# A four-layer graph network kernel: another order for its first three groups, a last group in two halves, and two shifts made by GpSimd

### What is the reference?

```python
for layer in (attention, graph_isomorphism, graph_convolution, gated_recurrent):
    h = relu(layernorm(x))                     # (x - mean) / sqrt(var + 1e-5)
    x = x + layer(h, adj)
# attention (4 heads of 32):
#   hW = h @ W; e = leaky_relu(a1.hW[i] + a2.hW[j], 0.2); e = where(adj > 0, e, -9e15)
#   out = softmax(e) @ hW
# graph_isomorphism: relu(((1 + eps) * h + adj @ h) @ W1 + b1) @ W2 + b2
# graph_convolution: adj @ (h @ W) + b
# gated_recurrent, 5 steps:
#   m = (adj != 0).T @ (h @ weight[l]); h = gru_cell(m, h, w_ih, w_hh, b_ih, b_hh)
# result: x + h * nodemask
```

### Which lines change?

The slots 2 to 5 get orders of their own: ScalarE exponentiates before it keeps `hT` and `hW`; VectorE keeps `e_parts` before the attended rows and makes the last of the four subtractions of the row maximum in two groups; TensorE makes the scores of three graphs before the last mask, turns `adj` a slot earlier, and in slot 4 masks and scores before the second layer's products. The fused weights of the recurrent layer are made in slots 3 to 7 and not 3 and 4, their maxima in slots 5 to 13. The last group of the recurrent layer is mixed, turned, finished and stored in two halves of two graphs, with the sum on VectorE and not on GpSimd; the three groups before it are turned and finished at other places of their queues. `shift_of` moves from VectorE to GpSimd, as two operations. The diff, cut to its core:

```diff
# gpsimd
+        def shift_of(group, n):
+            pool.wait_ge(rstd_ready[n], group.count)
+            pool.tensor_tensor(shift[n][:, :], mean_var[n][:, :, 0], rstd[n][:, :], ALU.mult).then_inc(mean_scaled[n], 1)
+            pool.wait_ge(mean_scaled[n], group.count)
+            pool.tensor_tensor(shift[n][:, :], zero_tile[:, :], shift[n][:, :], ALU.subtract).then_inc(shift_ready[n], 1)
         def slot(at, number):
-            if at(4):
+            if number == 4:
+                shift_of(at(4), 1)
+            if number == 5:
+                shift_of(at(4), 1)
+            if at(4) and number > 4:
                 add_self(at(4))
+            if number == 4:
+                centre(at(1), 0)
...
+            if at(5):
+                shift_of(at(5), 2)
             if at(4):
                 bias(at(4), 0, t["b2"])
...
                 less_max(at(2), 2)
+            if at(2) and number > 3:
                 less_max(at(2), 3)
-            if at(0) and number > 0:
+            if at(0) and number > 0 and number < 3:
                 centre(at(0), 0)
+            if at(0) and number > 3:
+                centre(at(0), 0)
+            if at(3) and number > 4:
+                shift_of(at(3), 1)
# tensor
-        def scores(group):
+        def scores(group, first=0, end=GROUP):
...
+            if number == 3:
+                scores(at(2), 0, GROUP - 1)
+            if at(2) and number > 2:
                 mask(at(2), 3)
...
-            if number == 3:
-                turn_adj(at(3))
+            if number == 2:
+                turn_adj(at(2))
...
-                gru.fuse(pe, 0)
-                gru.fuse(pe, 1)
-                gru.fuse(pe, 2)
+                turn_y0(at(1))
+                gru.turn(pe, 2)
+                gru.fuse(pe, 0)
...
+            if number == 5:
+                pe.wait_ge(hid_ready[1], 2)
+                gru.fuse(pe, 3)
# scalar
-            if number == 2:
+            if number == 3:
                 keep_hT(at(1))
-                gru.keep(act, 0)
...
             if at(2):
                 exponential(at(2), 0)
+            if number == 2:
+                keep_hT(at(1))
...
             if at(2):
                 exponential(at(2), 1)
+            if number == 2:
+                keep_adjT(at(2))
             if number == 3:
-                gru.keep_fused(act, 2)
+                keep_hW(at(2))
+            if number == 5:
+                gru.keep_fused(act, 3)
+            if number == 6:
+                gru.keep_fused(act, 4)
# vector
-        def shift_of(group, n):
-            dve.wait_ge(rstd_ready[n], group.count)
-            v.scalar_tensor_tensor(shift[n][:, :], mean_var[n][:, :, 0], -1.0, rstd[n][:, :], ALU.mult, ALU.mult)\
-                .then_inc(shift_ready[n], 1)
+        def less_last(group):
+            g = GROUP - 1
+            dve.wait_ge(max_done, group.graph_count(g))
+            v.tensor_tensor(prob[:, g, :, :], prob[:, g, :, :],
+                            top[:, g, :].unsqueeze(2).to_broadcast([128, HEADS, NODES]),
+                            ALU.subtract).then_inc(last_shifted, 1)
...
+            if number == 2:
+                keep_e_lo(at(2))
+            if number == 3:
+                keep_e_lo(at(2))
             if at(3):
                 keep_attended(at(3))
                 keep_sums(at(3))
# the recurrent layer's end, vector
+        def last_mix(two):
+            ...
+            for k in range(2):
+                cols = slice(k * half * NODES, (k + 1) * half * NODES)
+                v.tensor_tensor(r[two.s][:, cols], r[two.s][:, cols], zc[two.s][:, cols], ALU.mult).then_inc(half_mixed, 1)
+                dve.wait_ge(half_mixed, k + 1)
+                v.tensor_tensor(t["h0T"][:, bass.ds(two.graph + k * half, half), :],
+                                r[two.s][:, cols].rearrange("p (g n) -> p g n", g=half),
+                                zh[two.s][:, cols].rearrange("p (g n) -> p g n", g=half), ALU.add).then_inc(half_ready, 1)
+        def last_finish():
+            last, half = last_ended(), GROUP // 2
+            for k, bank in enumerate(HALF_BANKS):
+                dve.wait_ge(half_back, k + 1)
+                for g in range(half):
...
-            if ended is not None and ended.count > GROUPS - STREAMS:
-                finish(ended)
+            if j == SLOTS * ROUNDS + STREAMS - 1:
+                last_finish()
```

More of the change, by code:

```diff
@@ L243, in keep @@
         elif lot == 2:
-            last = a.copy(self.gf[:, GRU_STEPS, :], bank[:, 0:384])
+            last = a.copy(self.gf[:, GRU_STEPS, :], P[:, B_EDGE, 0:384])
         else:
@@ L477 @@
 LAYERS = range(4)
+SHARED = 2
 class FirstTiles:
@@ L503, in __init__ @@
         self.half_tile = one("half_tile", [128, GROUP])
+        self.zero_tile = one("zero_tile", [128, GROUP])
         self.x_attended = ctx.enter_context(nc.semaphore("x_attended"))
@@ L559, in first_layers @@
     shift_ready = {n: sem(f"shift_ready{n}") for n in (1, 2)}
+    mean_scaled = {n: sem(f"mean_scaled{n}") for n in (1, 2)}
     y_ready = [sem(f"y_ready{n}") for n in LAYERS]
@@ L857, in mask @@
                gone[group.odd][:, g, :].unsqueeze(1).to_broadcast([128, HEADS, NODES]), True, False)
-        def scores(group):
+        def scores(group, first=0, end=GROUP):
             pe.wait_ge(e_lo, group.count)
-            for g in range(GROUP):
+            for g in range(first, end):
                 rows = slice(g * ROWS, (g + 1) * ROWS)
@@ L966, in slot @@
                 sum_up(at(3))
+            if number == 4:
+                turn_attended(at(3))
+                turn_sums(at(3))
+                pe.wait_ge(gru.layers_loaded, gru.all_layers_loaded)
+                pe.wait_ge(gru.fused_kept, 1)
+            if number == 6:
+                pe.wait_ge(gru.fused_kept, 4)
+            if number == 7:
+                pe.wait_ge(gru.fused_kept, 5)
+            if number == 8:
+                pe.wait_ge(gru.kept, 4)
+            if number == 12:
+                pe.wait_ge(gru.maxed, 9)
+            if number == 13:
+                pe.wait_ge(gru.link, 2)
+            if at(4) and number > 4:
+                neighbours(at(4), 0, B_SUM, adjT1[at(4).odd], adjT1_ready,
+                           (hid_ready[1], at(4).before(1)), (z_ready[0], at(4).before(1)))
+            if at(3) and number < 4:
+                turn_attended(at(3))
+                turn_sums(at(3))
+            if at(3) and number > 4:
+                turn_attended(at(3))
+                turn_sums(at(3))
             if number == 3:
                 gru.turn(pe, 1)
[L969 to L982, removed]
             if at(2) and number > 2:
@@ L985, in slot @@
                 mask(at(2), 1)
-            if number == 3:
-                gru.turn(pe, 2)
-            if at(4):
+            if number == 4:
+                neighbours(at(4), 0, B_SUM, adjT1[at(4).odd], adjT1_ready)
+            if at(4) and number > 4:
                 hidden(at(4), 0, B_TURN,
@@ L998, in slot @@
                 pe.wait_ge(score_weights.picks, 2)
-            if at(2):
+                scores(at(2), 0, GROUP)
+            if number == 3:
+                scores(at(2), GROUP - 1, GROUP)
+            if at(2) and number > 3:
                 scores(at(2))
@@ L1038, in slot @@
                 turn_prob(at(2), 1)
-            if number == 3:
-                gru.fuse(pe, 3)
-            if at(1) and number > 3:
+            if number == 4:
+                gru.fuse(pe, 1)
+                out_0(at(4))
+            if number == 2:
+                gru.turn(pe, 0)
+            if at(1) and number > 4:
                 turn_y0(at(1))
@@ L1045, in slot @@
                 turn_prob(at(2), 3)
+            if number == 4:
+                turn_y0(at(1))
+                gru.fuse(pe, 2)
             if number == 1:
@@ L1135, in exponential @@
         def exponential(group, g):
-            act.wait_ge(shifted, group.graph_count(g))
+            if g == GROUP - 1 and group.number < SHARED:
+                act.wait_ge(last_shifted, group.count)
+            else:
+                act.wait_ge(shifted, group.graph_count(g) - min(group.number, SHARED))
             a.activation(prob[:, g, :, :], prob[:, g, :, :], ACT.Exp, scale=t["gates_b"][:, E_UNSCALE:E_UNSCALE + 1])\
@@ L1154, in slot @@
                 score_weights.pick_rows(act)
-            if at(3) and number > 3:
+            if at(3) and number > 4:
                 keep_hW(at(3))
@@ L1158, in slot @@
                 keep_probT(at(3), 2)
+            if number == 5:
+                rstd_of(at(4), 1)
+                keep_hT(at(2))
+                gru.keep_fused(act, 2)
             if number == 4:
-                gru.keep_fused(act, 3)
+                gru.keep(act, 2)
+                gru.keep_fused(act, 0)
                 act.wait_ge(gru.layers_loaded, gru.all_layers_loaded)
@@ L1169, in slot @@
                 keep_e(at(2))
+            if number == 3:
+                gru.keep(act, 0)
```

(159 more changed lines are left out.)

70 lines of the change are left out of this document (40 added, 30 removed).

### What does the profiler show before the change?

One profiled execution on the slowest core, in us unless ns is written; L12 is line 12 of the kernel. 1 busy time (PEld: TensorE's weight loads), 2 busy tenths in 40 slices (PEclk: granted clock), 3 DMA queues, 4 the chain that ended last, 5 costly groups with the idle time before them and its releaser, 6 DMA issues. The chain is left out here.

```text
span 634.4 us, 14614 instructions
## 1 busy us (share of the span) xinstructions
PE 607.7 (96%) x5070; PEld 387.2 (61%) x5070; DVE 525.4 (83%) x1312; ACT 553.2 (87%) x1042; POOL 402.3 (63%) x361
## 2 busy tenths in 40 slices
PE   5899999999999999999999999999999999999994
PEld 3567778788888887556545455555555555554552
DVE  6678898988888888889979888888788787787875
ACT  4688899999999999787988888898988889888883
POOL 3456777778877877367577656555565655555564
PEclk9999999999999999999999999999999999999998
DMA  8101011111100000224322324334243423335332
GB/s 182 49 4 54 18 48 32 52 40 33 52 20 18 19 19 1 51 51 62 57 50 51 67 51 85 71 78 80 56 83 67 84 56 80 67 68 84 70 81 67
DMA packets 113643, 35.79 MB, mean 56 GB/s; under 512 B 86625, under 2 KB 113570, under 8 KB 113570
## 3 DMA queue, kind: packets, MB, share of 16 engines
q1 hardware_dynamic: 113424, 34.79, 26.4%
q10 hardware_dynamic: 146, 0.07, 0.0%
HBM read 9.67 MB, written 4.19 MB: 22 GB/s over the span
## 5 line engine op out<-in xcount | busy, mean ns | idle before, releaser
L53 PE MATMUL psum<-h_parts,gru_w 128*128 128x512 f16 x720 | 182.5, 379 | 1.0 <-DVE r L1792 0.8
L53 PE MATMUL psum<-t_parts,gru_w 128*128 128x512 f16 x720 | 181.5, 379 | 0.0
L1751 POOL TENSOR_TENSOR h0T<-r,zh 128x512 f32<-128x512 f32 x80 | 101.6, 1270 | 107.2 <-DVE r L1788 107.1
L1745 POOL TENSOR_TENSOR zh<-z,h0T 128x512 f32<-128x512 f32 x80 | 103.9, 1299 | 34.2 <-ACT z L1720 33.8
L53 PEld LDWEIGHTS psum<-h_parts,gru_w 128*128 128x128 f16 x720 | 69.8, 98 | 82.7 <-DVE r L1792 4.2
L53 PEld LDWEIGHTS psum<-t_parts,gru_w 128*128 128x128 f16 x720 | 66.8, 98 | 66.5 <-DVE t_parts L1775 1.7
L1633 DVE TENSOR_TENSOR h_parts<-h0T,h_parts 128x512 f16<-128x512 f32 x80 | 65.1, 813 | 38.9 <-ACT h_parts L1620 38.7
L1717 ACT CAST t_parts<-psum 128x512 f16<-128x512 f32 x80 | 46.8, 585 | 35.8 <-PE psum L53 35.8
L720 POOL TENSOR_TENSOR prob<-prob,row_max 128x512 f32<-128x512 f32 x64 | 64.5, 1040 | 10.9 <-DVE row_max L1327 10.4
L1775 DVE TENSOR_TENSOR t_parts<-psum,t_parts 128x512 f16<-128x512 f32 x80 | 55.1, 689 | 18.9 <-ACT t_parts L1717 16.6
L1720 ACT ACTIVATE z<-psum,gates_b 128x512 f32<-128x512 f32 x80 | 62.2, 778 | 5.7 <-PE psum L53 0.9
(11 more groups left out here) (148 smaller groups left out, 1126.1 us busy)
## 6 DMA issues: line engine op xcount, KB each, us to landing
x_all<-in_x SPq DMA_DIRECT2D x16, 256.0 KB, 3.8
adj<-in_adj SPq DMA_DIRECT2D x16, 256.0 KB, 3.0
out_x<-y SPq DMA_DIRECT2D x14, 256.0 KB, 2.5
h_nodes<-h_parts SPq DMA_TRANSPOSE x80, 3.1
out_x<-zT SPq DMA_DIRECT2D x2, 256.0 KB, 2.3
gw<-in_L_gnn_weight SPq DMA_DIRECT2D x1, 320.0 KB, 5.4
W<-in_L_gnn_W SPq DMA_DIRECT2D x2, 128.0 KB, 3.1
wi<-in_L_gnn_w_ih SPq DMA_DIRECT2D x1, 192.0 KB, 5.5
```

Source lines behind the costliest of these rows:

```text
L53: return nc.tensor.matmul(out, lhsT, rhs, start=start, stop=stop)
L1745: pool.tensor_tensor(by_graph(zh[now.s][:, :]), by_graph(z[now.s][:, :]), state(now), ALU.mult)\
L1751: pool.tensor_tensor(state(now), by_graph(r[now.s][:, :]), by_graph(zh[now.s][:, :]), ALU.add)\
```

### What were the times without the change?

| | before |
|---|---|
| time, median of 3 runs | 635.74 us |
| the profiled execution's own time | 636.28 us |
| its span in the profile | 634.4 us |
| TensorE matmul busy | 607.7 us (96%) |
| ScalarE busy | 553.2 us (87%) |
| VectorE busy | 525.4 us (83%) |
| GpSimd busy | 402.3 us (63%) |
| granted TensorE clock, mean | 0.995 |

### What happened to the run time?

The kernel needs nearly the same time, 0.23% less.

| | before | after |
|---|---|---|
| time, median of 19 runs | 635.74 us | 634.34 us |
| lowest to highest | 634.36 to 637.10 us | 633.81 to 634.58 us |
| ratio, 95% interval | | 0.9977 (0.9969 to 0.9984) |
| profiled execution's own time | 636.28 us | 634.49 us |
| its span | 634.4 us | 632.6 us |

A forecast was written before the change was run, and what follows sets the result against it. ScalarE was taken as the limit between the start-up and the recurrent layer. The terms summed as 635.7 - 4.5 (start-up) + 1.5 (shifts) - 0.6 (end) = 632.1 us, range 627.5 to 637.0 us.

The forecast's parts named there:

- The start-up: First groups: their own order takes away ScalarE idle time, shortening the start-up by an estimated 5 us, counted as 4.5.
- The shifts: Steady slots: GpSimd's shift comes a quarter microsecond late for ScalarE, up to 3 us over about 12 slots, counted as 1.5.
- The end: Last group: halves on VectorE overlapping the transposes replace GpSimd's 1.26 us addition and 1.12 us of VectorE; gain about 0.6 us.
- The other side: Both normalisations: GpSimd delays ScalarE half a microsecond twice per slot, some 12 us; start-up wins only 4; 643 us.

### Why was the prediction right about the side and wrong about the size?

The main cause of the measured 1.4 us is two gains, and a part of the change that does not pay. The other places and halves at the end, put alone into the kernel before, win 1.0 us (634.50 against 635.48). The shifts on GpSimd, alone, win 1.4 us (634.08 against 635.48), and 2.2 us within the change (634.34 against 636.58 with the shifts back on VectorE). The own order of the first groups, which was to bring nearly everything, brings nothing: with the shifts on VectorE it costs 2.1 us (636.58 for own order and end, 634.50 for the end alone), and in the full change 1.0 us is missing from the sum of the other two parts (1.0 and 1.4 won alone, 1.4 together).

That the side came out right is in part luck. With the start-up's term at nothing, the forecast's other two terms give 635.7 + 1.5 - 0.6 = 636.6 us, slower than before; the kernel came out faster because the shifts won time where they were counted as a cost, and the end won more than counted.

**The start-up, counted as 4.5 us of gain: this step failed.** The forecast said rightly that time is won only where ScalarE's idle time is taken away, and then summed the steps by which the activations of the second and third groups would come earlier. They did: the third group's came 4.43 us earlier, close to the number. But at the fourth group the lead was 1.43 us. (Set beside an execution of the same old start-up whose first products were as fast as the change's, and counted from the first group's activations, the two leads are 3.4 and 0.4 us.) From the second group's activations to the third's ScalarE was busy 10.45 instead of 12.45 us, and from there to the fourth's 15.37 instead of 13.70 us: the attention's work had overtaken the second layer's work and the fused weights, and the same engine had to do it a slot later. The delayed second-layer output also held up VectorE's moments of the next group, so that GpSimd's centring waited 4.87 us and ScalarE stood 1.36 us for a shift queued behind it.

Over the stretch from 13.2 to 57.5 us ScalarE was idle 9.84 us before and 9.21 us after, 0.6 us less; that is what should have been counted, not the advance of a milestone. Even the 0.6 us is not safely the order's. With only the end's places changed, so with the start-up of the kernel before, the same stretch of another profiled execution has 8.88 us of idle time.

**The shifts, counted as 1.5 us of cost: the sign was wrong.** The forecast was that a shift made by GpSimd behind its centring would come late for ScalarE in each slot. The small wait was there, 0.18 us in a steady slot where a quarter was said. What the forecast left out is what the shift suffered on VectorE. In the kernel before, a shift that began at 82.45 us, while GpSimd was in a 1.28 us addition begun at 82.14, took 1.00 us instead of 0.15 and ended as the addition did, and ScalarE stood for 1.01 us. The forecast read one steady slot, in which the shift began at 128.97 and found GpSimd about to end, and took it for all. The profiled execution of the kernel before has four waits of 0.86 to 1.01 us for that shift between 51 and 115 us, three of them by this collision. Moving GpSimd's addition ahead of the centring, with the shift left on VectorE, won 1.5 us (633.43 against 634.96), and in the kernel with the own order 4.5 us (632.13 against 636.58; 3.9 against the kernel before beside each). Each collision gone was expected to shorten its slot by 1.2 us, 4.8 and 6.0 us in all; in the traces the slots became 2.5 us shorter in the first kernel and 3.8 us in the second, about 0.8 us for each true collision. Why the median of the first moved by 1.5 us only is not settled; its times fall in two clumps (632.18 to 633.46 and 634.81 to 635.18 us).

The Trainium skill, page "SBUF — State Buffer", section "SBUF: two separate sides", says that VectorE and GpSimd share a pair of ports as an exclusive lock held for the whole instruction, also when a VectorE operation has two SBUF inputs and GpSimd's reads SBUF. By that rule the shift must wait for the addition to end, and the trace agrees: it ends at 83.45 us, the addition at 83.42.

**The end, counted as 0.6 us of gain:** the direction was right and the size small; measured 1.0 us by the medians and 1.3 us by the trace's last 28 us. The term counted only the halves. The places in the queues bring about half of it: with the transposes of the last four groups behind the gate products on TensorE, the three before the last finished a slot later on VectorE, and the last group whole, the trace wins 0.7 us there.

**The other side,** GpSimd making ScalarE wait half a microsecond twice in each slot, did not come: after 60 us ScalarE waits for GpSimd's shift 3.7 us in all, and 4.2 us for VectorE's before.

That the own order's 2.1 us of cost with the shifts on VectorE is the collisions alone is shown in part: its trace has five waits of 1.00 us after the start-up where the kernel before has three, and with the addition moved the cost is gone by the medians (632.13 against 633.43 us, the end alone being worth 1.0), though not in the two traces, where 0.9 us is left of it. That the order steers slots into the collision by making VectorE a little later (it puts a maximum of 0.54 us into each of the slots 5 to 10) is argued, not shown. Its later slots are not free either. With the shifts on GpSimd, counted from the activations of slot 2, the own order's lead at those of slot 9 is 1.1 us over the kernel with the shifts on GpSimd alone, and from there to those of slot 14 it takes 75.59 us against 74.17; with the addition moved the lead is 1.0 us and the same five slots take 75.84 us against 73.68. The lead is spent there. The last two maxima of the fused weights and the steps from them to the weights' scale stand in slots 9 to 13 now, and the two slots behind them are as short as without the own order (14.83 and 14.84 us with the shifts on GpSimd). That they are the cause is argued from this; which of the displaced pieces does it was not tried.

### What carries over to other kernels?

When an engine limits the stage behind a start-up, count how much of its idle time a new order removes over the whole start-up; the earlier arrival of one milestone may be work put off. Read every occurrence of a small instruction between two busy engines, not one: a 0.15 us operation that sometimes takes 1.0 us, and then ends with another engine's instruction, is waiting for it, and the other instruction can be moved as well as this one.

### What did the runs show of the hardware?

VectorE's scalar_tensor_tensor of 128x4 from SBUF took 0.15 us or up to 1.11 us, depending on when in GpSimd's 128x512 instruction it began: it ended 0.01 to 0.03 us behind that instruction in 29 of 32 cases in the kernel before. Its tensor_scalar of the adjacency seems to be held up too, in the changed kernel for 1.47 us instead of 0.40, ending 0.28 us behind GpSimd's addition; with the shifts back on VectorE it took 0.97 us and ended 0.28 us behind the same addition.

The first of the two:

```profile
50.44 1.27 POOL L713 TENSOR_TENSOR adjT<-adjT,self_eye 128x512 f32<-128x512 f32 x1
50.52 1.47 DVE L1379 TENSOR_SCALAR gone<-adj 128x512 bf16<-128x512 f32 x1
```

The start-up also differs between executions of one instruction order. The eight products of the first projection (`W,hT`, at 13 us) took 2.08 us in the profiled executions of the kernel before and of the end alone, and 1.16 us in those of the end's places alone and of the kernel before with the addition moved, whose programs are the same up to there; the profile gives the granted clock from 13 to 17 us in the kernel before as 1.00, so that column does not explain it. The next activations came 14.7 us behind the first ones where the products were slow and 13.7 us where they were fast (15.2 us with the shifts on GpSimd alone, whose granted clock is 0.96 between 13.2 and 57.5 us). With the own order the distance was 11.8 us whether they took 1.70 us (shifts on VectorE) or 1.16 us (the change). This fits the spread of the times, 2.7 us over the kernel before's 19 runs and 0.8 us over the changed kernel's, though no run isolates it.
